# A graph layer and a mixture of experts in one kernel: the first expert prepared in the last graph stage, the second norm of a stage moved back, and one subtraction of the opening given to GpSimd

## The edit

1. `First` holds the buffers of expert 0 (raw weights, high and low parts, `b2_b`, `pad`, table). They lie where `xn16`, `counts`, the tables and the one-hots of the graph phase lie, so they are free once the last aggregation is done (`agg_ready` = 13). In the last graph stage SP then loads expert 0 and `b2_b`; ScalarE copies quarter j ahead of `gates(j)`, VectorE subtracts it in `cell_out(j)`. GpSimd's constants stand between the last stage and the end part's `route`; the table of blocks follows the last `posu` on VectorE; fill 0 and ScalarE's table load for Gelu also move into the graph phase. The expert phase starts with the load of the first block and fills 1 to 7.
2. `normalise` is split in two parts: part 0 (moments, `t_row`) stays where it was, part 1 (moments, `rows`) comes after the four `hTl`.
3. `low(c)` is removed from VectorE; GpSimd does the five subtractions in a row after its constants, ahead of the wait for `st_xn`.

```diff
@@ SP, stage(s), last stage
+                else:
+                    sp.wait_ge(agg_ready, GROUPS)
+                    load_expert(sp, W1, W2, fe.raw, 0, keep.ld_raw_e[0])
+                    sp.dma_start(fe.b2_b[:, :], b2.rearrange("e n -> (e n)").unsqueeze(
+                        0).broadcast_to([P, EXPERTS * DIM])).then_inc(keep.ld_b2, 16)
@@ SP, end of the graph phase
+            sp.wait_ge(keep.tab_ready, 1)
+            sp.wait_ge(keep.moe_const, 1)
+            fill_end(sp, fe, rows_d, 0, keep.st_pad0)
@@ GpSimd, opening
+            for c in range(5):
+                pool.wait_ge(xnh_ready, c + 1)
+                g_.tensor_tensor(xn16[:, 1, 5 * c:5 * c + 5, :], xs_chunk(c),
+                                 xn16[:, 0, 5 * c:5 * c + 5, :], ALU.subtract).then_inc(
+                                     xnl_ready, 1)
+            pool.wait_ge(xnl_ready, 5)
             pool.wait_ge(st_xn, 96)
@@ GpSimd, after the stages
+            pool.wait_ge(agg_ready, GROUPS)
+            ... iota ecap, steps, numbers; memset pad; iota pad -> moe_const
             route(None, GROUPS - 1, 0, TILES - FULL_GROUPS * TPG)
@@ ScalarE, gates(j)
+                    if not s.build_tiles:
+                        act.wait_ge(agg_ready, GROUPS)
+                        act.wait_ge(keep.ld_raw_e[0], 64)
+                        a_.activation(fe.weights(j)[0], fe.raw[:, j, :], ACT.Copy).then_inc(
+                            keep.w_hi0, 1)
@@ VectorE, opening: low(0) .. low(4) removed
@@ VectorE, stage(s)
                 if s.routes:
-                    normalise(r, 1 - s.parity, TPG, st)
+                    normalise(r, 1 - s.parity, TPG, st, 0)
                 late(s, 0)
                 ... agg low, h low
+                if s.routes:
+                    normalise(r, 1 - s.parity, TPG, st, 1)
@@ VectorE, cell_out(j), after late(s, j + 1)
+                    if not s.build_tiles:
+                        dve.wait_ge(keep.w_hi0, j + 1)
+                        hi, lo = fe.weights(j)
+                        v_.tensor_tensor(lo, fe.raw[:, j, :], hi, ALU.subtract).then_inc(
+                            keep.w_lo, 1)
@@ VectorE, end of the graph phase: the table of blocks, instruction for instruction
@@ expert phase: SP
-            load_raw(0, 0); wait tab_ready, moe_const; fill(0, st_pad0)
             sp.wait_ge(st_pad0, 16)
             load_block(0, 0)
             for e in range(1, EXPERTS):
-                fill(e, st_pad)
-            sp.dma_start(b2_b ...)
+                fill_end(sp, fe, rows_d, e, st_pad)
             sp.wait_ge(st_pad, 16 * (EXPERTS - 1))
@@ expert phase: ScalarE and VectorE: expert 0's copies and subtractions removed;
   take_x(0), split_x(0) come first
```

More of the change, by code:

```diff
@@ L189, in program @@
                       for i in range(8)]
+        keep.tab_ready, keep.moe_const, keep.st_pad0, keep.ld_b2, keep.w_hi0, keep.w_lo = (
+            sem(n) for n in ("moe_tab", "moe_const", "st_pad0", "ld_b2", "w_hi0", "w_lo"))
+        keep.ld_raw_e = [sem(f"ld_raw_e{p}") for p in range(2)]
         gnn_phase(nc, sem, keep, xn_d, sums_d, rows_d, out, x, src, dst, W_rel, b_rel, W_root,
                   W_ih, b_ih, b_hh, W_fc, b_fc, kln_w, kln_b, vln_w, vln_b, Wr, br, ln_g, ln_b,
-                  b1)
+                  b1, W1, W2, b2)
         moe_phase(nc, sem, keep, rows_d, spare_d, W1, W2, b2, out)
@@ L221, in gnn_phase @@
     with ExitStack() as ctx:
+        with ExitStack() as first:
+            fe = keep.first = First(Memory(nc, first), "e0_")
         m = Memory(nc, ctx)
+        xn16 = m.sbuf("xn16", [P, 2, SRC_BLOCKS, DIM], F16)
+        counts = m.sbuf("counts", [P, 2, SRC_BLOCKS, PADDED], F16)
+        a_tab = m.sbuf("a_tab", [PART, WINDOWS * PARTS, 2], F16)
+        k_tab = m.sbuf("k_tab", [PART, WINDOWS * PARTS, 2], F16)
+        oh_a = m.sbuf("oh_a", [PART, RING, SLICES, P], F16)
+        oh_k = m.sbuf("oh_k", [PART, RING, SLICES, KEYS + 1], F16)
         ones = m.sbuf("ones", [P, P], F32)
@@ L686, in _ @@
             each_stage(pool, stage)
+            pool.wait_ge(agg_ready, GROUPS)
+            last = Steps(pool, last_step)
+            g_.iota(fe.ecap[:, :], pattern=[[CAP, EXPERTS]], base=0, channel_multiplier=0,
+                    allow_small_or_imprecise_dtypes=True)
+            g_.iota(fe.steps[:, :], pattern=[[SLOTS, MORE]], base=SLOTS, channel_multiplier=0,
+                    allow_small_or_imprecise_dtypes=True)
+            g_.iota(fe.numbers[:, :], pattern=[[1, LIST]], base=0, channel_multiplier=0,
+                    allow_small_or_imprecise_dtypes=True)
+            last.did(g_.memset(fe.pad[:, :, :], 0.0))
+            last.settle()
+            g_.iota(fe.pad[:, :, DIM:DIM + 1], pattern=[[P, SUB], [0, 1]], base=NODES,
+                    channel_multiplier=1,
+                    allow_small_or_imprecise_dtypes=True).then_inc(keep.moe_const, 1)
             route(None, GROUPS - 1, 0, TILES - FULL_GROUPS * TPG)
@@ L1460, in moments @@
                     dve.wait_ge(rs_ready, 2 * r + turn + 1)
[L1462 to L1466, removed]
+                if part == 0:
+                    moments(lambda u: x2[:, parity, u, :], 0)
+                    for u in range(tiles):
+                        ins = v_.tensor_scalar(t_row[:, u, :], x2[:, parity, u, :],
+                                               mv2[:, u, 0:1], rs2[:, 1, u:u + 1],
+                                               ALU.subtract, ALU.mult)
+                    ins.then_inc(t_ready, 1)
+                    return
                 dve.wait_ge(t_ready, r + 1)
@@ L1649, in moe_phase @@
         block = ctx.enter_context(nc.Block())
-        def first_weights(j):
-            if j < 2:
-                return tuple(w[:, 0, j, :] for w in w1)
-            return tuple(w[:, 0, 4 * (j - 2):4 * (j - 1), :].rearrange("p m n -> p (m n)")
-                         for w in w2)
         def wait_some(eng, of, count):
@@ L2006, in _ @@
             take_meta(0)
[L2007 to L2013 removed]
+            split_x(0)
             dve.wait_ge(ld_b2, 16)
+            dve.wait_ge(e_col_ready, 1)
             def expert(e, pair, parity, base, count):
```

235 lines of the change are left out of this document (102 added, 133 removed).

## The computation

```
xn   = layernorm(x)
agg  = segment_sum(xn[src], dst)                      # over the edges
h    = relu(agg @ W_rel + b_rel + xn @ W_root)        # 512
i,f,g,o = split(h @ W_ih.T + b_ih + b_hh)             # f is not used
x2   = x + sigmoid(o)*tanh(sigmoid(i)*tanh(g)) @ W_fc + b_fc + mix(xn)
t    = layernorm(x2)
router: logits = t @ Wr + br; softmax; two best of 8 experts, weights normed to 1
expert e: y = gelu((layernorm(t)*ln_g[e] + ln_b[e]) @ W1[e] + b1[e]) @ W2[e] + b2[e]
out  = x2 + weighted sum of the two experts' y
```

## The kernel as it stood

| | |
|---|---|
| median of the runs | 1179.6 us |
| the profiled execution | 1178.95 us, span 1177.4 us |
| TensorE matmuls / weight loads | 1032.2 us busy (88%) / 990.9 us (84%) |
| VectorE / ScalarE / GpSimd | 687.3 us (58%) / 527.6 us (45%) / 307.0 us (26%) |
| mean granted TensorE clock | 0.937 of full speed |

### Profiler output for the unedited kernel

One profiled execution on the slowest core, in us unless ns is written; L12 is line 12 of the kernel. 1 busy time (PEld: TensorE's weight loads), 2 busy tenths in 40 slices (PEclk: granted clock), 3 DMA queues, 4 the chain that ended last, 5 costly groups with the idle time before them and its releaser, 6 DMA issues. The chain is left out here.

```text
span 1177.4 us, 24685 instructions
## 1 busy us (share of the span) xinstructions
PE 1032.2 (88%) x8618; PEld 990.9 (84%) x8619; DVE 687.3 (58%) x1798; ACT 527.6 (45%) x1259; POOL 307.0 (26%) x342
## 2 busy tenths in 40 slices
PE   1635999999999999999999989972899999999997
PEld 1325899998989999899999989961899999999997
DVE  6987566656566665756666553123455555555554
ACT  4631344353433435344342523212466666665664
POOL 6130000202011020211202021021356565546633
PEclk9857899999999999999999999555899999999999
DMA  7431000101011010101101010005736672745712
GB/s 250 120 125 44 1 20 9 46 1 45 4 42 37 10 45 1 45 8 38 42 5 45 1 36 18 11 22 171 197 74 154 179 195 36 185 102 123 184 33 36
DMA packets 66316, 80.75 MB, mean 69 GB/s; under 512 B 9334, under 2 KB 57824, under 8 KB 66108
## 3 DMA queue, kind: packets, MB, share of 16 engines
q1 hardware_dynamic: 40924, 48.87, 13.8%
q0 software_dynamic: 25312, 30.80, 12.0%
HBM read 58.16 MB, written 22.37 MB: 68 GB/s over the span
## 5 line engine op out<-in xcount | busy, mean ns | idle before, releaser
L210 PE MATMUL bank<-hTh,w_ihh 128*128 128x250 f32 (+1 forms) x624 | 193.9, 311 | 4.4 <-DVE hTl L1549 4.3
L674 POOL DMA_INDIRECT rows_d<-rows,posu x50 | 64.4, 1288 | 458.7 <-DVE posu L1527 367.1
L212 PE MATMUL bank<-hTh,w_ihl 128*128 128x250 f32 (+1 forms) x624 | 180.8, 290 | 0.0
L211 PE MATMUL bank<-hTl,w_ihh 128*128 128x250 f32 (+1 forms) x624 | 180.6, 289 | 0.0
L2022 DVE TENSOR_TENSOR gTl<-bank,gTh 128x256 fp32r<-128x256 f32 x224 | 94.8, 423 | 139.5 <-ACT gTh L1884 133.4
L722 ACT ACTIVATE counts<-bank 128x450 f16<-128x450 f32 x175 | 95.7, 548 | 133.7 <-PE bank L882 127.7
L882 PE MATMUL bank<-oh_k,oh_a 125*128 125x225 f16 x1050 | 139.0, 270 | 16.8 <-DVE oh_k L1235 16.8
L892 PE MATMUL bank<-counts,xn 128*128 128x250 f16 (+1 forms) x1300 | 149.8, 268 | 2.3 <-issue 2.3
L1235 DVE TENSOR_TENSOR oh_k<-iota_row,k_tab 125x1356 f16<-125x1356 f16 x175 | 149.9, 856 | 0.0
L1878 ACT ACTIVATE bank<-bank,colsT 128x256 f32<-128x256 f32 x224 | 100.1, 447 | 102.0 <-PE bank L212 81.1
L210 PE MATMUL bank<-xTh,w1h 128*128 128x256 f32 x448 | 129.6, 289 | 10.9 <-POOLq L1793 4.5
(11 more groups left out here) (245 smaller groups left out, 2244.8 us busy)
## 6 DMA issues: line engine op xcount, KB each, us to landing
raw_e<-in_L_ffn_W SPq DMA_DIRECT2D x32, 512.0 KB, 6.5
x_blk<-rows_d SPq DMA_DIRECT2D x29, 260.0 KB
w1h<-in_L_ffn_W POOLq DMA_DIRECT2D x7, 1024.0 KB, 9.3
w2h<-in_L_ffn_W POOLq DMA_DIRECT2D x7, 1024.0 KB, 11.8
raw<-in_L_gnn_W_ih SPq DMA_DIRECT2D x6, 512.0 KB, 3.7
xn_row<-xn_d SPq DMA_DIRECT2D x12, 250.0 KB
x_row<-in_x SPq DMA_DIRECT2D x12, 250.0 KB
out<-x SPq DMA_DIRECT2D x12, 250.0 KB
```

The costliest lines, as they stand in the source:

```text
L210: nc.tensor.matmul(out, lh, rh, start=start, stop=False)
L211: nc.tensor.matmul(out, lh, rl, start=False, stop=False)
L212: return nc.tensor.matmul(out, ll, rh, start=False, stop=stop)
L674: pool.indirect_dma_start(out=rows_d, out_offset=bass.IndirectOffsetOnAxis(ap=posu[:, u, c:c + 1], axis=0), in_=rows[:, u, :], in_offset=N ...
```

## Measured

The kernel now needs 2.8% less time.

The changed kernel takes 1145.3 us (median of 4 executions, 1144.4 to 1152.1), 0.972 of the time before (95% interval 0.968 to 0.976). The forecast was 1140. Its profiled execution took 1145.97 us with a span of 1144.2, so 33.0 us less than the profiled one of before, where the sum had said 38.9.

The account below looks back on a forecast made before the run. TensorE, busy nearly throughout, was taken as the bound, losing time to `aggl` waits and half clock. +4.6 - 14.5 - 17.2 + 1.2 - 13.0 = -38.9 from 1178.95 gave 1140.0 us; range 1129 to 1158.

Parts of the forecast that it names:

- Second norm later: Stages 1 to 11: the norm moved behind `hTl` removes TensorE's waits for `aggl`, -14.5 us.
- The ten waits: Middle stages: TensorE's ten waits for `aggl` share 8.1 us, 9.7 with 0.16 hidden in each, all saved.
- stage 11 with its half clock: Stage 11 gives back its wait, 3.1 + 0.2 us, and 1.5 for the half clock behind it.
- Opening: Before stage 0: VectorE sheds five subtractions (-7.1 us) but stands for GpSimd's five (+11.7), net +4.6.
- Last graph stage: No wait for `aggl`, and full clock through the gates: `posu` at 765.0 instead of 782.16, -17.2 us.
- the cover of 2.0 us: Last graph stage: ScalarE's first gate at 744.6, TensorE needs its bank at 746.6, so TensorE doesn't stop.
- rival (c): Expert phase gains -9 or less as loads collide; ScalarE's weight wait outruns 1.6 us of cover: 1147 us, chance 0.13.
- rival (a): Last graph stage: the clock falls although the wait is gone, price 12.9 us: 1153 us, chance 0.27.
- Between: Between graph stages and expert phase: GpSimd's constants now stand ahead of its scatters and root, +1.2 us.
- Expert phase: First block's load issued at once, no stop for `b2_b`: second block's transposes at 821.9 instead of 834.90, -13.0 us.

Follow-up runs that it names:

- e2: The kernel before with only the second part of `normalise` moved behind `hTl`: 1147.2 us, ratio 0.971.
- e1: The changed kernel with the five subtractions of the opening back on VectorE: 1145.0 us.
- e3: The changed kernel with 32 bytes of unused SBUF ahead of the first expert's tiles: 1152.2 us (1142.0 to 1153.8).
- e4: The changed kernel with the second norm back ahead of `aggl` in the last graph stage alone: 1163.1 us.
- e13: The changed kernel with `b2_b` loaded ahead of the first expert's weights in the last graph stage: 1156.0 us.
- e7: The changed kernel with a semaphore of its own for the first quarter of the first expert's weights: 1144.6 us.
- e6: The changed kernel with SP's wait for the seven fills behind the second block's load instead of ahead of it: 1147.6 us.

## Review

### Why the prediction was right, and where not

**Second norm later** was right in mechanism: all twelve waits went. The ten waits gave 11.8 us instead of 9.7, stage 11 with its half clock 4.4 instead of 4.8. A stage got 1.14 us shorter; e2 with tiles at their old addresses got 1.08, so 0.07 a stage go with something else of the change, the moved tiles perhaps (argued, no run isolates it), which had not been in the sum. `cell_out(0)` behind the norm cost nothing, as put.

**Opening.** Right that the engines exclude each other, and so that VectorE pays with GpSimd's time: 10.5 + 2.4 = 12.9 us for 7.1 saved. The Trainium skill (SBUF — State Buffer, "Who interferes with whom") has the ports that the two engines share held for the whole instruction by the one that issues first, while the other stands. The 3.27 us agree: that one-hot starts at 52.76, behind GpSimd's 52.55, and ends behind it. The 11.05 us agree on the standing, but not on the order as the trace has it, for VectorE's instruction is recorded from 33.79 on and GpSimd's first from 34.12. Two sizes were off. GpSimd's subtraction took 2.58 and 2.76 us, not 2.34, which makes 5.8 by the one-hots' end (56.34 to 62.18). And 1.5 more came on the way to stage 0 in this execution. TensorE stood at 0.50 from 78.6 to 112.7 us here, and from 72.7 to 103.4 with a short stretch at full clock between them before; that this is the cause is argued, not tried, and over all executions the opening cost 6.1. The form foreseen, one lengthened one-hot beside each subtraction, was wrong: `keys(1)` waited out four of them at once, and a single one-hot met the fifth.

**Last graph stage**: -16.6 against -17.2, with the clock at 1.00 up to the logits, as put. The step that was mis-sized is the landing of the first expert's weights, taken as 7.9 us after issue from a stretch where hardly anything else was loading. Its own rows showed traffic at the new place, 129 GB/s from 735.4 to 738.2 before the change. It took 9.96 here (726.68 to 736.64) and 10.5 in e1, beside GpSimd's four scatters and `b2_b`. So the cover of 2.0 us ("it doesn't stop"; 1.6 in rival (c)) was none, and stops of 0.3 to 0.9 us decided over some 9 us of clock. In a part of the executions the clock therefore fell as in rival (a), for 9 us instead of its 12.9, and for a cause that stood in the forecast's own step. That the median isn't one of those is luck: it was one execution of four here, and four of six in e3, which differs only by 32 unused bytes. The Trainium skill (TensorE: Matmul & The Clock Gate, "What's actually happening") has the clock fall for idleness and come back with sustained work. The fall agrees with e4 and e13, and with e7, where neither the stop nor the early fall is there. The return is seen in e7 after 10 us, and not in e4's 41.8 us without a gap.

**Between**: +1.4 against +1.2, no more to say.

**Expert phase**: -9.0 against -13.0, the step that failed, in its last part. First load to first matmul 6.28 us (6.46 put), the second block's transposes 14.35 us nearer to the last `posu` (13.0 put), as its wait was 0.4 and not 1.3. But the sum ended there and held all later blocks at their old time. They gave back 5.4. The third block gave 2.2, since the second expert's 4 MB of weights now run into its load. Eight blocks of even experts gave 1.9, for the new distance of the tiles; the rest is small or lies in blocks that wait, where one execution differs from the next. No row of before could show the distance; that the diff moved tiles in SBUF could have been read, and was costed at nothing without a word.

**Rival (c)** describes this phase better than the forecast does. It had -9 for it, a wait of ScalarE for the weights that runs over its cover, and 1147 us, which is nearer to 1145.3 than 1140 is. It was right on the number by another way, though: the second block came in time, and the collision that it named cost 2.2 us, at the third.

Of the 5.8 us between the sum and the result, the opening has 2.7 and the expert phase 4.0; the last graph stage and the stretch behind it 0.8; the stages gave 1.7 more than forecast and hid a part of that.

### What to carry to other kernels

A stop of TensorE should be priced by what it does to the clock as well as by its length: ahead of a long stretch of narrow matmuls, stops of 0.5 to 0.9 us were each followed by the loss of some 9. A load moved beside other traffic needs a landing time from a stretch with such traffic, and a wait on a quarter of it instead of the whole is cheap insurance. A gain read at one block or one stage should be read again at the end of the phase: e6's 1.7 us were gone there. Where a change adds or reorders tiles, compare the time of one unchanged matmul in both traces before looking for any other cause.

### What the runs showed of the hardware

- The time of a matmul depends on where its two operands lie. With an expert's weights and xT and gT 0 bytes apart modulo 128, a block of 96 matmuls of 256 columns and four transposes took 11.95 us, at 32 bytes 11.72, at 64 bytes 11.67, at 96 bytes 11.84; at 96 only the layer in which xT moves past w1 was slow, 120.0 ns a matmul against 116.8 at 32. Moving both by 32 bytes changed a block that doesn't wait by 0.03 us at most (e3 against the changed kernel).
- One VectorE instruction of 0.55 us with two SBUF inputs stood for 11.05 us beside four GpSimd instructions issued back to back: it didn't get in between them.
- In the last graph stage the grant went from 1.00 to 0.50 within 2.1 us behind stops of 0.5 to 3.0 us, and during the one of 3.4, and stayed there through 26 to 42 us of unbroken work in e1, e13 and e4. Behind stops of 0 to 0.4 us it held at least up to the logits, matmuls of 8 columns.
